# Cross-attention stage: where the second bfloat16 parts of q and k are made

### What does this kernel compute?

```python
q = query @ qw.T + qb            # 256 x 256 per batch
k = key @ kw.T + kb              # 120 x 256 per batch
q = q.reshape(B, T, H, hd).transpose(0, 2, 1, 3)      # H = 16 heads, hd = 16
k = k.reshape(B, S, H, hd).transpose(0, 2, 1, 3)
q1, q2 = (q[..., :sd], q[..., sd:])                   # sd = 8
k1, k2 = (k[..., :sd], k[..., sd:])
logits_1 = jnp.einsum('bhtd,bhsd->bhts', q1, k1) * SCALING
logits_2 = jnp.einsum('bhtd,bhsd->bhts', q2, k2) * SCALING
a1 = jax.nn.softmax(logits_1, axis=-1)
a2 = jax.nn.softmax(logits_2, axis=-1)
diff_weights = a1 - lam * a2
attn_output = jnp.einsum('bhts,bhsd->bhtd', diff_weights, v)
```

### Which lines change?

GpSimd copies part 1 itself.

In the cross stage ScalarE no longer makes part 1. GpSimd makes it with a `tensor_copy` from float32 to bfloat16 right behind its first subtraction (waiting for its own result), and then goes on to its second subtraction. The stores, the loads and all other streams are as they were, and the self stage too.

```diff
--- before.py
+++ after.py
@@ -1183,10 +1183,6 @@
                         act.wait_ge(s_pw[p], 32 * len(range(p, n_batches, 3)))
                 act.activation(cparts[:, 0, :], cqk[:, :], ACT.Copy).then_inc(c_hi, 1)
 
-            def copy_parts1(A):
-                act.wait_ge(c_rest, A.n + 1)
-                act.activation(cparts[:, 1, :], cqk_rest[:, :], ACT.Copy).then_inc(c_mid, 1)
-
             def cross_step(at_lag):
                 X, A, B, M, S, O, R = (at_lag(lag) for lag in range(7))
                 if O.on:
@@ -1284,8 +1280,6 @@
                     for f in range(FC):
                         act.activation(oT[:, f, :], p_q[:, f * T:(f + 1) * T], ACT.Identity,
                                        bias=cv_bias[:, f:f + 1]).then_inc(c_oT, 1)
-                if A.on and not shared(A):
-                    copy_parts1(A)
                 if A.on and shared(A):
                     copy_k(A)
                     copy_parts0(A, at_lag(2))
@@ -1303,8 +1297,6 @@
                 yield
                 if S.on:
                     cross_exp(S, 7)
-                if A.on and shared(A):
-                    copy_parts1(A)
 
             run_both(act, step, cross_step, n_batches, LAGS, C_LAGS)
 
@@ -1663,6 +1655,10 @@
                     if past(A.n, 1):
                         pool.wait_ge(c_lo, A.n)
                     pool.tensor_tensor(cqk_rest[:, :], cqk[:, :], cparts[:, 0, :], ALU.subtract).then_inc(c_rest, 1)
+                    n_rest = held(pool, A.n + 1)
+                    pool.wait_ge(c_init, C_N_INIT)
+                    pool.wait_ge(c_rest, n_rest)
+                    pool.tensor_copy(cparts[:, 1, :], cqk_rest[:, :]).then_inc(c_mid, 1)
                 yield
                 if A.on:
                     pool.wait_ge(c_mid, A.n + 1)
```

### What does the profiler show before the change?

One profiled execution on the slowest core, in us unless ns is written; L12 is line 12 of the kernel. 1 busy time (PEld: TensorE's weight loads), 2 busy tenths in 40 slices (PEclk: granted clock), 3 DMA queues, 4 the chain that ended last, 5 costly groups with the idle time before them and its releaser, 6 DMA issues. The chain is left out here.

```text
span 1956.9 us, 43668 instructions
## 1 busy us (share of the span) xinstructions
PE 1708.7 (87%) x14562; PEld 1195.0 (61%) x14562; DVE 1298.3 (66%) x2959; ACT 1085.4 (55%) x1701; POOL 858.6 (44%) x788
## 2 busy tenths in 40 slices
PE   3889999999999987798888999899998759999974
PEld 2566666667666654455555555555555448888853
DVE  3667766766677765688787888888888534443355
ACT  1456666666666655576666776776676411111234
POOL 4567766776777632211111111211111005777575
PEclk6899999999999998899899999999998769999987
DMA  4677778777877764556656566666664146777785
GB/s 119 143 194 175 177 192 187 188 172 188 190 179 177 195 161 102 132 127 124 124 127 126 126 136 128 133 130 130 123 125 94 35 114 182 182 196 179 194 287 196
DMA packets 312887, 302.86 MB, mean 155 GB/s; under 512 B 68850, under 2 KB 289972, under 8 KB 303440
## 3 DMA queue, kind: packets, MB, share of 16 engines
q1 hardware_dynamic: 302544, 288.72, 61.1%
q0 software_dynamic: 10240, 12.81, 3.9%
HBM read 188.42 MB, written 112.00 MB: 154 GB/s over the span
## 5 line engine op out<-in xcount | busy, mean ns | idle before, releaser
L1323 DVE TENSOR_REDUCE att_nmax<-self_p_mx 128x2 f32<-128x512 f32 x512 | 328.8, 686 | 202.8 <-PE self_p_mx L613 202.5
L1413 DVE TENSOR_REDUCE att_cross_nmax<-self_p_mx 128x8 f32<-128x960 f32 x256 | 294.8, 1152 | 106.4 <-PE self_p_mx L813 104.1
L1058 ACT ACTIVATE att_probs<-self_p_sc 128x1024 f32<-128x1024 f32 x256 | 261.1, 1020 | 98.4 <-PE self_p_sc L601 95.9
L1151 ACT ACTIVATE att_probs<-self_p_sc 120x1024 f32<-120x1024 f32 x256 | 261.8, 1023 | 76.1 <-PE self_p_sc L795 75.1
L613 PE MATMUL self_p_mx<-att_k_stack,att_q_stack 96*128 96x256 bf16 x1024 | 161.4, 278 | 55.2 <-DMA att_k_stack<-self_k_parts 47.4
L1665 POOL TENSOR_TENSOR att_qk_rest<-att_qk,att_parts 128x752 f32<-128x752 f32 x32 | 52.7, 1647 | 297.7 <-ACT att_parts L1184 297.7
L831 PE MATMUL self_p_pv<-att_probs,att_v_aug 120*32 120x256 f32 x2048 | 177.1, 420 | 0.8 <-ACT att_o_raw L1161 0.8
L601 PE MATMUL self_p_sc<-att_q_stack,att_k_stack 99*128 99x256 bf16 x1024 | 158.1, 277 | 12.7 <-ACT att_probs L1058 9.7
L813 PE MATMUL self_p_mx<-att_k_stack,att_q_stack 48*128 48x120 bf16 x2048 | 102.8, 222 | 75.7 <-DVE att_cross_nmax L1413 53.5
L1901 PE MATMUL ffn_p<-ffn_sw,ffn_hT 128*128 128x256 f32 x512 | 126.7, 404 | 26.1 <-ACT ffn_hT L1964 25.7
L613 PEld LDWEIGHTS self_p_mx<-att_k_stack,att_q_stack 96*128 96x128 bf16 x1024 | 95.7, 99 | 84.6 <-DMA att_k_stack<-self_k_parts 34.0
(11 more groups left out here) (180 smaller groups left out, 3613.4 us busy)
## 6 DMA issues: line engine op xcount, KB each, us to landing
att_q_stack<-self_q_parts SPq DMA_DIRECT2D x64, 256.0 KB, 5.8
expert_sums<-att_zeros SPq DMA_DIRECT2D x64, 256.0 KB, 8.7
att_q_stack<-cross_q_parts SPq DMA_DIRECT2D x128, 128.0 KB
ffn_w<-in_ffn_w SPq DMA_DIRECT2D x64, 256.0 KB
ffn_m_sb<-expert_sums SPq DMA_DIRECT2D x32, 512.0 KB, 5.5
self_q_parts<-att_parts SPq DMA_DIRECT2D x32, 384.0 KB
self_k_parts<-att_parts SPq DMA_DIRECT2D x32, 384.0 KB
att_k_stack<-self_k_parts SPq DMA_DIRECT2D x32, 384.0 KB, 7.9
```

Source lines behind the costliest of these rows:

```text
L1058: act.activation(probs[:, g % 4, :], p_sc[:, :, :].rearrange("p b n -> p (b n)"), ACT.Exp, scale=SCALE).then_inc(s_exp, 1)
L1151: act.activation(probs[0:KEYS, g % 4, :], p_sc[0:KEYS, :, :].rearrange("p b n -> p (b n)"), ACT.Exp, scale=C_SCALE).then_inc(c_exp, 1)
L1323: dve.tensor_reduce(nmax[:, M.slot, :, m], p_mx[:, m % 2, :].rearrange("p (c k) -> p c k", c=TC), AX_X, ALU.max, negate=True).then_inc(s_r ...
L1413: dve.tensor_reduce(cnmax[:, M.slot, :, :, 2 * m:2 * m + 2].rearrange("p c e h -> p e h c"), p_mx[:, :, 0:4 * KEYS].rearrange("p e (x k) - ...
```

### How fast was the old version?

| | |
|---|---|
| time, median of 3 runs | 1954.75 us (1954.07 to 1957.74) |
| the profiled execution's own time | 1959.0 us, span 1956.9 us |
| TensorE (PE) busy | 1708.7 us, 87% |
| VectorE (DVE) busy | 1298.3 us, 66% |
| ScalarE (ACT) busy | 1085.4 us, 55% |
| GpSimd (POOL) busy | 858.6 us, 44% |

### Did it help?

Run time went up by 1.3%.

The changed kernel takes 1980.43 us (median of 4 runs, 1978.44 to 1987.64) against 1954.97 us: ratio 1.0129, 95% interval 1.0105 to 1.0152, so about 25 us slower. The profiled execution took 1978.44 us with a span of 1976.6 us.

A forecast was written before the change was run, and what follows sets the result against it. The prediction took VectorE and TensorE together to bound the loop. The chain ending 2 to 2.5 us later, less 1.1 us given back, made net +1 to +1.4 us in roughly 25 batches, about +28 us: 1982 us, range 1945 to 2010.

The forecast's parts named there:

- net +1 to +1.4 us in about 25 steps: Cross-stage loop: later chain less the given-back hold, in roughly 25 batches, about +28 us; slower by over 0.2% 0.70.
- all operations of VectorE on SBUF operands as held: VectorE beside GpSimd: its operations on SBUF operands held while GpSimd runs one, read from an add of 1.38 us, mean 494 ns.
- ScalarE's relief: ScalarE's stream: losing its 0.84 us copy per batch, 27 us over 32 batches, is mostly off the path.
- The given-back hold: VectorE's add at 1310.46: its 1.1 us hold by GpSimd's second subtraction goes, as GpSimd is then done.
- The copy on GpSimd: GpSimd's new copy behind its first subtraction: estimated at 1.05 us, from half the two-operand slope of 1.6 ns per element.
- The hold on the chain: VectorE's four small casts and subtractions: end some 2 to 2.5 us later beside GpSimd's copy and subtraction; reductions and TensorE follow.
- a saved wait of 3.8 us on GpSimd: GpSimd before its second subtraction: the 3.8 us it sat waiting is mostly off the path.

### Why was the prediction right, and what it missed?

The prediction was 1982 us, slower with a chance of 0.70, by this sum: VectorE's chain of four small operations on the maxima is held for 2 to 2.5 us, 1.1 us of another hold is given back, net +1 to +1.4 us in about 25 steps, +28 us. Measured were 1980.43 us, +25 us.

**The main cause.** Casts of VectorE, and its additions and subtractions of two SBUF operands, stand still in this kernel while GpSimd copies or subtracts in SBUF, and the change puts 2.4 us of GpSimd's work (0.81 + 1.62) exactly where that chain runs. The chain's second operation went from 225 to about 740 ns, its third from 194 to 1636 ns. With the changed kernel's GpSimd work merely moved behind the chain and the gate operations that follow it, and no instruction changed, the time fell from 1980 us to 1935.5 us (ratio to the kernel before 0.993 instead of 1.013); with a copy and a subtraction added there in the old kernel, into a spare tile, it rose to 2055.5 us (ratio 1.054). The Trainium skill, "SBUF — State Buffer", section "🔬 SBUF: two separate sides", says that VectorE and GpSimd share a port pair under a lock held for the whole instruction, and that VectorE wants it in a 2-port mode, or with two SBUF inputs while GpSimd reads SBUF. The traces agree as far as they go: the held operations end within 0.1 us of the end of GpSimd's instruction, and the cast took 1636 instead of 194 ns, which is no even sharing of speed; in which mode the casts ran, no run shows.

Not every operation of VectorE on SBUF was held. In the self stage of the changed kernel its batch-norm statistics, which read one SBUF tensor, ran inside GpSimd's subtraction and took 0.75 us for two, as they did in the two batches where GpSimd was idle:

```profile
107.10 2.13 POOL L1628 TENSOR_TENSOR att_qk_rest<-att_qk,att_parts 128x1024 f32<-128x1024 f32 x1 [1.17 <-ACT att_parts L1118]
107.28 0.75 DVE L1374 BATCH_NORM_STATS2 att_stats<-att_y_sum 128x6 f32<-128x256 f32 x2
```

The prediction read all operations of VectorE on SBUF operands as held. For the operations that it counted that was so; as a general reading it is too wide.

**The sum per step.** The shortest steps are at the full clock (a mean granted clock of 1.00), and their length is the length without holds plus the holds. With no hold (the old kernel, second subtraction cut to 8 columns) it is 21.52 us. The other kernels:

| kernel | holds per step, us | 21.52 + holds | shortest step |
|---|---|---|---|
| before | 1.39 - 0.29 = 1.10 on the add | 22.62 | 22.59 |
| changed | 0.52 + 1.44 = 1.96 on the chain | 23.48 | 23.48 |
| changed, GpSimd's copy behind the chain | 1.09 - 0.29 = 0.80 on the add | 22.32 | 22.32 |
| changed, second subtraction cut to 8 columns | 0.52 + 0.03 on the chain | 22.07 | 22.05 |
| before, ScalarE's copy cut to 8 columns | 0.76 - 0.29 = 0.47 on the add | 21.99 | 21.97 |
| changed, with ScalarE's copy back into a spare tile | 0.52 + 1.44 | 23.48 | 23.48 |

**ScalarE's relief is off the path: right.** The prediction took the 0.84 us copy that ScalarE loses as mostly worthless. With it put back into a spare tile the changed kernel took 1980.9 us, the same. Cutting the copy in the old kernel did gain 26 us (1951.0 to 1925.3). There GpSimd's second subtraction also started earlier and held the add for 0.47 instead of 1.1 us, which at the full clock is worth 0.62 us per step, some 16 us in 25 steps. Where the other 10 us come from no run isolates: the old kernel with no hold on the add at all was no faster (1927.8 us).

**The given-back hold is on the path: right.** The prediction gave back the 1.1 us by which GpSimd's second subtraction had held an add of VectorE. That add went from a mean of 494 to 292 ns, and in the old kernel with the second subtraction cut to 8 columns, so without that hold, the shortest step is 1.07 us shorter and the time is 1927.8 against 1951.0 us.

**The copy on GpSimd: mis-sized.** The estimate was 1.05 us, from the slope of two-operand operations halved; it took 0.81 us. The Trainium skill, "GPSIMD Engine Reference", section "3.1 Elementwise — side-by-side cycle accounting", gives 1.03 cycles per element for bodies of at most two operations. At 1.2 GHz and 752 elements that would be an estimate of 0.65 us before the instruction's fixed part, which is nearer to the 0.81 us of the trace than my 1.05.

**The hold on the chain: slightly too large.** Predicted were 2 to 2.5 us, measured 1.96; the copy accounts for 0.24 us of the difference. The net per step at the full clock was 23.48 - 22.59 = +0.89 us, below the +1 to +1.4 of the prediction, whose own terms give +0.9 to +1.4. Over 25 steps that is +22 us.

**Missing from it: TensorE's clock and the waits for stack loads.** Only 13 of the last 25 steps before and 9 of those after are at the full clock. On average these 25 steps took 24.02 us before and 24.99 us after, so 1.43 and 1.51 us above the shortest. Before, part of that came from waits for stack loads (16.7 us from 830 to 1440 us): the step with the longest of them, 4.1 us, took 29.39 us at a mean clock of 0.83, and behind that wait TensorE ran at half clock (0.50 from 949 to 954 us). After, these waits nearly vanished (1.3 us), and those for VectorE grew to 1.9 us at the longest. The windows of a slower step after, and last one of a step at the full clock (us, busy time of the engines, and in the third column from the end the granted clock):

```profile
1335.00:1340.00 5.00, 4.98 (x59) 3.26 (x57) 4.49 (x7) 4.51 (x9) 3.96 (x3) 1.00 0.29 83
1340.00:1345.00 5.00, 2.65 (x23) 1.31 (x24) 4.83 (x12) 1.98 (x5) 0.09 (x1) 0.69 0.09 23
1345.00:1350.00 5.00, 5.00 (x32) 3.15 (x31) 2.44 (x9) 1.34 (x2) 0.00 (x0) 0.63 0.76 167
1350.00:1355.00 5.00, 4.29 (x56) 2.51 (x55) 4.77 (x14) 3.39 (x5) 1.37 (x4) 1.00 0.88 193
...
1315.00:1320.00 5.00, 2.65 (x36) 1.19 (x34) 4.83 (x10) 2.97 (x5) 1.26 (x1) 1.00 0.03 8
```

From 1340 to 1345 us TensorE was busy for 2.65 of 5 us, and the clock went to 0.69 and then 0.63 on average, that is to half (1.2 of 2.4 GHz) for part of these stretches. But from 1315 to 1320 us, with a wait of 1.87 us in it, TensorE was busy for the same 2.65 us and kept the full clock. So which wait costs the clock is not shown, only that some steps lose it. The lower clock and the waits for loads are worth about the same before and after (1.43 and 1.51 us), so the sum came out near although it did not hold them: 25 x 0.97 = +24 us over the last 25 steps. That is luck in part. With less hold it doesn't cancel: the changed kernel with the second subtraction cut to 8 columns has 1.41 us less hold per step and gained 1.91 us per step on average. The first six steps of the stage gave 8.3 us back in the profiled pair; that was not predicted, and no run isolates it.

### What carries over to other kernels?

Before work is moved to GpSimd to save a hand-over, look at what VectorE does in the stretch that GpSimd would fill: casts, and additions and subtractions of two SBUF operands, there last until GpSimd's instruction ends, and a saved wait of 3.8 us on GpSimd bought nothing. The same instructions 2.4 us later, under VectorE's reductions out of PSUM, made the kernel faster than before. When a run that cuts one operation down gains more than expected, see first in its trace which other operations it moved.

### What was not expected of the hardware?

- Holds between GpSimd and VectorE simply add up in this loop, to 0.03 us per step in six kernels, as long as TensorE keeps its full clock.
- VectorE's reductions out of PSUM were not held. In the changed kernel the one at 1312.48, beside GpSimd's subtraction of 1.66 us from 1311.96, took 1.16 us, and so did the one at 1309.95, with GpSimd idle:

```profile
1309.95 1.16 DVE L1405 TENSOR_REDUCE att_cross_nmax<-self_p_mx 128x8 f32<-128x960 f32 x1 [0.50 <-PE self_p_mx L813]
...
1312.48 1.16 DVE L1405 TENSOR_REDUCE att_cross_nmax<-self_p_mx 128x8 f32<-128x960 f32 x1 [0.34 <-PE self_p_mx L813]
```

- Nor were its batch-norm statistics of one SBUF tensor: 0.75 us inside a GpSimd subtraction and 0.75 us without.
- Holds can cost more than themselves. With waits of TensorE for VectorE of up to 1.9 us, steps of 23.5 to 24.0 us at the full clock stand beside others of about 25.0 (mean granted clock 0.93) and 26.2 us (0.87). With the copy and the subtraction added in the old kernel, and waits of up to 3.0 us, all of the last 25 were at 0.87 or 0.88, and 3.0 us of holds came to 27.27 - 21.52 = 5.75 us per step.
